# Plain fp32 weight products in the last pairs of a four-layer graph network, with new timetables and dense inputs

## The diff under test

- For pairs 6 and 7 the products with W_gcn and W_att take plain fp32 operands: one fp32 product in place of three fp32r products. ScalarE copies the aggregation whole, and the subtraction on VectorE falls away for them.
- The last pair is handled by graphs in layer 3 as well (its aggregation, statistics, scales, product and residual), where before only layer 4 was, and it was split by graph there.
- The inputs lie so in HBM that each load of a pair of x, of a pair of adj, and of a weight block reads one dense stretch.
- 28 dummies in place of 29, in other places; the constant of the scores is computed after the first transposes and not ahead of all; the split of W_2 is made in two halves.
- New timetables for all engines, and new PSUM banks.

The diff, cut to its core (other places in the timetables, the banks, and a rewriting of `wait(...)` into `wait_ge(...)` are left out; code for the options SCORES_LATER and SUMS_ON_PE, which are off, too):

```diff
 SP_ORDER = {
-    "ldsm": [0],
-    "ldx": [(1, 2), 3, 9, 10, 11, 19, 20, 27],
-    "ldw": [4, 7, 8, 14, 22, 25, 26],
-    "ldwv": [5],
+    "ldx": [(0, 1), 2, 9, 10, 13, 14, 17, 20],
+    "ldsm": [3],
+    "ldwv": [4],
+    "ldw": [5, 6, 7, 21, 22, 23, 24],
...
 PE_ORDER = {
-    "sconst": [0],
-    "turn0": [(1, 2), 4, 12, 14, 27, 29, 58, 62],
-    "score": [3],
-    "w2": [5, 6, 19, 20, 36, 37, 69, 70],
+    "turn0": [(0, 1), 4, 14, 15, 27, 31, 54, 55],
+    "score": [2],
+    "sconst": [3],
+    "w2": [5, 6, 18, 19, 34, 37, 67, 68],
...
-    "agg3": [56, 64, 65, 77, 95, 109, 113, 115],
-    "wgcn": [66, 67, 72, 80, 101, 112, 116, 117],
-    "s4row": [82, 83, 99, 108, 114, 122, 123, (127, 128)],
-    "agg4": [93, 96, 110, 118, 119, 125, 129, (131, 132)],
-    "watt": [111, 120, 121, 124, 126, 130, 133, (134, 135)],
+    "agg3": [66, 69, 78, 79, 95, 109, 113, (115, 117)],
+    "wgcn": [73, 74, 81, 82, 97, 112, 116, (118, 119)],
+    "s4row": [86, 91, 103, 108, 114, 123, 125, (129, 131)],
+    "agg4": [94, 101, 110, 120, 121, 127, 130, (133, 135)],
+    "watt": [111, 122, 124, 126, 128, 132, 134, (136, 137)],
...
-WARM_UPS = {('sconst', 0): 7, ('turn0', 0): 12, ('turn0', 1): 4, ('score', 0): 4, ('turn0', 2): 2}
+WARM_UPS = {('turn0', 0): 16, ('turn0', 1): 2, ('score', 0): 6, ('turn0', 2): 2, ('w2', 0): 2}
+
+SCORES_LATER = 0
+WHOLE_GCN = (6, 7)
+WHOLE_ATT = (6, 7)
+SUMS_ON_PE = ()
...
+        def whole(s, p):
+            return agg_f32[:, WHOLE_GCN.index(p) if s == 3 else len(WHOLE_GCN) + WHOLE_ATT.index(p)]
+
+        def is_whole(s, p):
+            return p in (WHOLE_GCN if s == 3 else WHOLE_ATT)
...
             def load_x(p, lo, hi):
-                sp.dma_start(xs[:, p, lo:hi, :], x[:, p, lo:hi, :])\
+                sp.dma_start(xs[:, p, lo:hi, :], x[p, :, lo:hi, :])\
...
             def agg_hi_copy(s, p, lo, hi):
+                if is_whole(s, p):
+                    act.copy(whole(s, p)[:, :, lo:hi, :], by_chunk(f"agg{s}", p, lo, hi)).then_inc(done[f"agg{s}_hi"], hi - lo)
+                    return
...
+            def weigh_whole(dst, s, p, b, n, first=True):
+                for c in range(chunks):
+                    last = pe.matmul(dst, whole(s, p)[:, c, b, :], wts[:, n, c * feat:(c + 1) * feat], start=(first and c == 0),
+                                     stop=(c == chunks - 1), skip_group_check=True)
+                return last
...
             def wgcn(p, lo, hi):
+                if is_whole(3, p):
+                    pe.wait_ge(done["agg3_hi"], G * p + hi)
+                    for b in range(lo, hi):
+                        last = weigh_whole(by_graph("wgcn", p, b), 3, p, b, WGCN, first=(b == lo))
+                    last.then_inc(done["res3_ps"], hi - lo)
+                    return
...
             def watt(p, lo, hi):
+                if is_whole(4, p):
+                    pe.wait_ge(done["agg4_hi"], G * p + hi)
+                    for b in range(lo, hi):
+                        weigh_whole(of_graph("watt", p, b, 0, feat), 4, p, b, WATT).then_inc(done["res4_ps"], 1)
+                    return
```

More of the change, by code:

```diff
@@ new lines @@
+    "score": [2],
+    "sconst": [3],
[4 rows of a table added]
+    "trT": [12, 13, 26, 28, 48, 49, 85, 88],
+    "tin": [16, 17, 29, 30, 51, 52, 89, 90],
+    "tout": [20, 21, 32, 33, 53, 56, 92, 93],
+    "turn2": [35, 36, 50, 58, 72, 83, 98, 100],
+    "amT": [38, 39, 57, 62, 64, 76, 77, 102],
+    "wL1": [41, 43, 59, 60, 75, 96, 104, 105],
+    "agg2": [45, 46, 61, 65, 80, 99, 106, 107],
+    "late": [63],
+    "agg3": [66, 69, 78, 79, 95, 109, 113, (115, 117)],
+    "wgcn": [73, 74, 81, 82, 97, 112, 116, (118, 119)],
@@ L85 @@
[L85 to L89, removed]
+    "bhi": [10],
[4 rows of a table added]
+    "trans": [21, 22, 41, 43, 60, 70, 110, 114],
+    "trt": [24, 26, 44, 45, 71, 73, 116, 117],
+    "inner": [28, 29, 47, 48, 75, 77, 119, 120],
+    "h2": [50, 51, 67, 69, 89, 90, 129, 131],
+    "h2hi": [53, 56, 74, 79, 95, 118, 132, 133],
@@ new lines @@
+    "amt": [58, 63, 81, 83, 87, 102, 128, 140],
+    "hwagg": [64, 65, 80, 82, 103, 130, 139, 141],
+    "h3": [84, 85, 100, 101, 122, 142, 148, (150, 154)],
+    "a3hi": [88, 94, 105, 106, 126, 144, 151, (156, 157)],
+    "later": [98],
+    "h4": [109, 111, 123, 134, 146, 158, 159, (168, 169)],
+    "th": [112, 121, 135, 143, 152, 161, 165, (171, 175)],
+    "lth": [113, 124, 136, 145, 153, 162, 166, (172, 176)],
+    "e4": [115, 127, 138, 147, 155, 163, 167, (173, 177)],
+    "a4hi": [125, 137, 149, 160, 164, 170, 174, (178, 179)],
@@ L130 @@
+    "ulo": [15],
+    "consts": [17],
+    "blo": [21],
+    "att": [28, 29, 48, 56, 87, 104, 157, 165],
+    "rrow": [31, 32, 55, 60, 89, 105, 162, 169],
+    "deg": [34, 50, 54, 62, 64, 82, 94, 115],
+    "x1": [43, 44, 75, 77, 110, 117, 184, 185],
+    "degmax": [51, 57, 58, 67, 72, 93, 106, 161],
+    "stats2": [52, 61, 78, 79, 120, 121, 186, 188],
+    "rdeg": [53, 74, 91, 97, 98, 99, 134, 166],
[10 rows of a table added]
+    "gpre": [144, 145, 160, 170, 200, 237, 243, (246, 253)],
[10 rows of a table added]
 }
 POOL_ORDER = {
[3 rows of a table removed]
-    "self": [12, 24, 29, 48, 49, 53, 71, 77],
[4 rows of a table removed]
@@ L141 @@
-    "gscale": [27, 40, 41, 47, 59, 81, 86, 88],
-    "resc": [32, 39, 44, 45, 72, 73, 79, 80],
[3 rows of a table removed]
+    "rstd0": [(0, 1), 2, 4, 5, 6, 8, 14, 15],
+    "awsum": [3],
[3 rows of a table added]
+    "self": [13, 25, 36, 39, 44, 54, 75, 76],
[3 rows of a table added]
+    "resc": [33, 48, 55, 56, 57, 77, 83, 94],
+    "gscale": [38, 40, 53, 58, 68, 80, 87, (90, 91)],
[3 rows of a table added]
 }
 BANK = {
-    "score": [0],
+    "score": [2],
     "sconst": [0],
-    "late": [1],
[3 rows of a table removed]
-    "trT": [2, 7, 5, 2, 4, 4, 2, 5],
-    "w10": [(4, 5), (0, 1), (6, 7), (0, 1), (6, 7), (0, 1), (0, 1), (6, 7)],
@@ L157 @@
-    "amT": [5, 5, 3, 1, 0, 4, 2, 7],
[3 rows of a table removed]
[L161 to L164, removed]
+    "late": [4],
[3 rows of a table added]
+    "trT": [4, 5, 2, 6, 2, 3, 6, 6],
+    "w10": [(0, 1), (2, 3), (0, 1), (4, 5), (4, 5), (6, 7), (2, 3), (0, 1)],
+    "amT": [2, 4, 4, 0, 0, 6, 4, 2],
[3 rows of a table added]
+    "wgcn": [3, 6, 5, 6, 4, 2, 1, (0, 1)],
+    "s4row": [7, 6, 0, 3, 7, 1, 1, (0, 5)],
@@ L187, in graph_layers @@
     n_bk = bk.shape[0] // 2
-    assert x.shape[0] == P and width == 512 and len(PE_ORDER["turn0"]) == pairs
+    assert x.shape[1] == P and width == 512 and len(PE_ORDER["turn0"]) == pairs
     out_d = out.rearrange("(q b) n d -> q n b d", b=G)
@@ L344, in load_bias @@
             def load_bias(*_):
-                wait(sp, "bias_zero", 1)
+                sp.wait_ge(done["bias_zero"], 1)
                 sp.dma_start(bias_f32[0:2 * n_bk, :], bk).then_inc(done["bias_in"], 16)
@@ L355, in store @@
             def store(p, lo, hi):
-                wait(sp, "y", G * p + hi)
+                sp.wait_ge(done["y"], G * p + hi)
                 sp.dma_start(out_d[p, :, lo:hi, :], xs[:, p, lo:hi, :]).then_inc(y_stored, 16)
@@ L384, in wlo @@
             def wlo(n, *_):
-                wait(pool, f"wts_hi{n}", 1)
+                pool.wait_ge(done[f"wts_hi{n}"], 1)
                 pool.tensor_tensor(wts_lo[:, n, :], wts[:, n, :], wts_hi[:, n, :].bitcast(F32),
@@ L389, in inv_std @@
             def inv_std(s, p, lo, hi):
-                wait(pool, f"var_eps{s}", G * p + hi)
+                pool.wait_ge(done[f"var_eps{s}"], G * p + hi)
                 pool.tensor_tensor(rstd[:, s, p, lo:hi], var_eps[:, s, p, lo:hi], minus_half[:, 0:hi - lo], ALU.pow)\
@@ L394, in gscale @@
             def gscale(p, lo, hi):
-                wait(pool, "rstd3", G * p + hi)
-                wait(pool, "dh", G * p + hi)
+                pool.wait_ge(done["rstd3"], G * p + hi)
+                pool.wait_ge(done["dh"], G * p + hi)
                 pool.tensor_tensor(gcn_scale[:, p, lo:hi], rstd[:, 3, p, lo:hi], dh[:, p, lo:hi], ALU.mult)\
@@ L414, in selfm @@
             def selfm(p, lo, hi):
-                wait(pool, "rdeg", G * p + hi)
+                pool.wait_ge(done["rdeg"], G * p + hi)
                 wait(pool, "adj_gcn_t", G * (p - RING) + hi)
@@ L420, in resc @@
             def resc(p, lo, hi):
-                wait(pool, "dh", G * p + hi)
-                wait(pool, "deg_max", G * p + hi)
+                pool.wait_ge(done["dh"], G * p + hi)
+                pool.wait_ge(done["deg_max"], G * p + hi)
                 pool.tensor_tensor(gcn_rescale[:, p, lo:hi], dh[:, p, lo:hi], deg_max[:, p, lo:hi], ALU.mult)\
@@ L426, in gt @@
             def gt(p, lo, hi):
-                wait(pool, "self_mean", G * p + hi)
-                wait(pool, "adj_mean_t", G * p + hi)
+                pool.wait_ge(done["self_mean"], G * p + hi)
+                pool.wait_ge(done["adj_mean_t"], G * p + hi)
                 pool.tensor_tensor(adj_gcn_t[:, p, lo:hi, :], adj_mean_t[:, p, lo:hi, :], self_mean[:, p % RING, lo:hi, :],
@@ L432, in al4 @@
```

(176 more changed lines are left out.)

133 lines of the change are left out of this document (60 added, 73 removed), and 98 rows, old and new, of tables (ACT_ORDER, BANK, DVE_ORDER, PE_ORDER).

## What the kernel has to compute

```python
# layer 0: attention with three hops
e = leaky_relu(sj[None, :] + si[:, None] + ab, 0.2)            # sj, si: products of h @ Wv + bv with aw
T = A * exp(e); T = T / (sum(T, -1) + 1e-12)
x = x + relu(h @ Wk[0] + bk[0] + T @ h @ Wk[1] + bk[1] + T @ T @ h @ Wk[2] + bk[2])
# layer 1 (numbered 2 in the kernel): mean aggregation
x = x + relu(concat([h, (A @ h) / max(deg, 1e-6)]) @ W.T)
# layer 2 (3 in the kernel): normalised graph convolution
x = x + relu(dh[:, None] * (A + I) * dh[None, :] @ h @ W_gcn + bias)      # dh = rsqrt(deg + 1)
# layer 3 (4 in the kernel): attention by scores, no relu
s = (h @ w) @ a; E = exp(prelu(tanh((s[:, None] + s[None, :]) / 8) * 8, 0.1)) * A
x = x + (E / sum(E, -1)) * sum(A, -1) @ h @ w
```

## Baseline

| | before |
|---|---|
| time, median of 3 runs | 155.71 us (155.66 to 155.91) |
| the profiled execution's own time | 155.91 us |
| its span | 154.2 us (cores 153.4 to 154.2) |
| TensorE busy | 146.8 us, 95% |
| VectorE busy | 111.2 us, 72% |
| ScalarE busy | 97.4 us, 63% |
| GpSimd busy | 57.7 us, 37% |
| read from HBM, written | 5.65 MB, 2.10 MB |
| granted TensorE clock, mean over the core's span | 0.996 to 0.999 |

### Profiler output for the unedited kernel

How to read it: one execution, slowest core, us unless ns; L and a number is a source line. 1 busy time by engine, 2 the same in 40 slices (tenths; PEclk the granted TensorE clock), 3 DMA queues, 4 the chain that set the end, 5 groups by cost and what they waited for, 6 DMA issues and landing times. The chain is left out here.

```text
span 154.2 us, 3308 instructions; the slowest of 8 cores (153.4 to 154.2 us)
## 1 busy us (share of the span) xinstructions
PE 146.8 (95%) x924; PEld 131.8 (85%) x924; DVE 111.2 (72%) x433; ACT 97.4 (63%) x232; POOL 57.7 (37%) x119
## 2 busy tenths in 40 slices
PE   7999999999999999999999999999999998987991
PEld 7999888888899888888999888888998897987891
DVE  1604864899476368655679978558799899999993
ACT  3306797579793595528764588763896499168920
POOL 3400030163421703946426310190596260625420
PEclk9999999999999999999999999999999999999999
DMA  3899996000000000000000000000000001001263
GB/s 109 180 209 258 293 220 203 4 0 0 4 0 0 4 0 4 0 0 0 2 4 0 2 0 0 4 0 0 0 2 4 0 4 68 4 0 64 74 204 136
DMA packets 6253, 7.94 MB, mean 52 GB/s; under 512 B 726, under 2 KB 4188, under 8 KB 6236
## 3 DMA queue, kind: packets, MB, share of 16 engines
q1 hardware_dynamic: 6092, 7.62, 18.1%
q10 hardware_dynamic: 144, 0.13, 0.2%
HBM read 5.65 MB, written 2.10 MB: 50 GB/s over the span
## 5 line engine op out<-in xcount | busy, mean ns | idle before, releaser
L391 POOL TENSOR_TENSOR rstd<-var_eps,minus_half 128x2 f32<-128x2 f32 (+1 forms) x34 | 23.9, 709 | 64.3 <-DVE var_eps L642 64.2
L463 ACT ACTIVATE h_of<-xs,shift,rstd 128x256 f32<-128x256 f32 x48 | 26.0, 601 | 12.3 <-DVE shift L647 11.9
L631 DVE BATCH_NORM_STATS2 stats<-xs 128x6 f32<-128x256 f32 x64 | 23.4, 412 | 3.6 <-DMA xs<-in_x 3.5
L812 PE MATMUL banks<-wts_hi,agg_hi 128*128 128x256 f32 x64 | 19.0, 297 | 0.6 <-DVE agg_lo L702 0.6
L812 PE MATMUL banks<-wts_hi,agg_lo 128*128 128x256 f32 x64 | 18.0, 281 | 0.0
L812 PE MATMUL banks<-wts_lo,agg_hi 128*128 128x256 f32 x64 | 18.0, 281 | 0.0
L678 DVE SCALAR_TENSOR_TENSOR xs<-banks,xs 128x512 f32<-128x512 f32 x16 | 11.0, 687 | 7.1 <-PE banks L950 4.4
L812 PE MATMUL banks<-wts_hi,h2t_hi 128*128 128x512 f32 x32 | 13.1, 411 | 0.0
L655 DVE TENSOR_TENSOR h0t_lo<-banks,h0t_hi 128x512 fp32r<-128x512 f32 (+1 forms) x9 | 5.6, 630 | 10.3 <-ACT h0t_hi L496 7.4
L812 PEld LDWEIGHTS banks<-wts_hi,agg_hi 128*128 128x128 f32 x64 | 12.1, 189 | 0.9 <-issue 0.8
L812 PE MATMUL banks<-wts_hi,h2t_lo 128*128 128x512 f32 x32 | 12.6, 394 | 0.0
(11 more groups left out here) (113 smaller groups left out, 388.8 us busy)
## 6 DMA issues: line engine op xcount, KB each, us to landing
xs<-in_x SPq DMA_DIRECT2D x7, 256.0 KB, 8.2
wts<-in_w SPq DMA_DIRECT2D x7, 256.0 KB, 6.0
out<-xs SPq DMA_DIRECT2D x7, 256.0 KB, 2.4
adj_sb<-in_adj SPq DMA_DIRECT2D x8, 128.0 KB, 7.7
xs<-in_x SPq DMA_DIRECT2D x2, 128.0 KB, 2.3
wv_t_sb<-in_wv_t SPq DMA_DIRECT2D x1, 256.0 KB, 5.2
w_att_t_sb<-in_w_att_t SPq DMA_DIRECT2D x1, 256.0 KB, 6.1
gcn_bias_row<-in_b_gcn SPq DMA_DIRECT2D x1, 128.0 KB, 7.6
```

What stands on the lines that cost most here:

```text
L391: pool.tensor_tensor(rstd[:, s, p, lo:hi], var_eps[:, s, p, lo:hi], minus_half[:, 0:hi - lo], ALU.pow)\
L463: last = act.activation(h_of[s][:, p % RING, b, :], xs[:, p, b, :], ACT.Relu, bias=shift[:, s, p, b:b + 1], scale=scale[:, p, b:b + 1])
L631: last = dve.bn_stats(stats[:, s, p, b, :], xs[:, p, b, :])
L812: last = pe.matmul(dst, left[:, c, b, :], right(c), start=(first and c == 0 and i == 0), stop=(closes and c == chunks - 1 and i == 2), ski ...
```

## Forecast, written ahead of the run

TensorE was taken to set the time nearly everywhere, with VectorE setting its pace near the end. From 155.7 us, plus 2.2 for plain products, minus 3.0 near the end and 1.2 at the start: 153.7 us, range 151.6 to 155.8.

## Measured

Run time went down by 1.2%.

The changed kernel took 153.88 us (median of 4 runs, 153.60 to 154.14) against 155.69 us for the kernel before (155.45 to 155.91), a ratio of 0.988 with a 95% interval of 0.986 to 0.991. It is 1.8 us faster, and 153.7 us was forecast.

The account below looks back on a forecast made before the run.

Parts of the forecast that it names:

- The start, counted as 1.2 us: Ahead of the first transpose: 16 dummies for 19 and the score constant moved begin it some 2 us earlier; 1.2 us counted.
- a clock that may rise later: At the start: with late weights, a later clock rise could keep half of the some 2 us won before the first transpose.
- The plain products and the last stretch: Pairs 6 and 7 and the kernel's end: TensorE pays 2.2 us for plain products; less VectorE work wins 3 us.
- The 2.2 us: TensorE's added work: four changed pair products at 0.5 to 0.65 us each, from 2.08 us plain against 1.43 us fp32r.
- the stretches named: 120 to 130 and 135 to 140 us: VectorE holds TensorE up; most of 2.07 us idle time to be won.
- the 1 us of the last path: Path from an aggregation to its product at the end: without the subtractions, about 1 us won.
- a net 0.8 us: All but the start: 3.0 us won in the last stretch against 2.2 us paid for plain products.
- The dense loads, counted as nothing: Input loads: worth nothing, since TensorE doesn't wait for them in the middle.
- A slower end through new stalls in the middle: Middle, no idle time before: new order stalls TensorE, 2.2 us not paid back, about 156.8 us; chance of slower 0.18.

## Review

### Why the prediction was right

**The main cause is the start.** The score constant, six tiny records of one column, stood between seven dummies and twelve. With that pause TensorE stayed at half pace until 8.7 to 10.5 us on all eight cores of the kernel before, by its trace. With the constant moved behind the score products, and the seven and twelve dummies joined, and no other part of the change but the dense inputs, the pace rose at 4.0 to 6.9 us and the kernel took 154.00 us, 1.7 us below the kernel before; the changed kernel took 153.88 us. The changed kernel with the old start put back took 155.37 us. So the start is worth 1.7 us in the old timetables and 1.5 us in the new ones, of 1.8 us in all.

**The start, counted as 1.2 us: the right place, under-sized, and by the wrong reason in part.** The prediction saw the first transpose stand behind dummies although its input was ready, and took 19 dummies made 16 for the gain, less half for "a clock that may rise later". It rose earlier instead. In one execution of the kernel with dense inputs, the same twelve dummies took 2.94 us on core 0 and 5.05 us on core 7, and the first product with W_2 began at 11.8 and at 14.3 us. The time is that of the slowest core, so the late one counted. Cutting dummies was not needed: the run that kept all 29 gained as much. On the slowest cores the first transpose did begin 2.6 us earlier (10.65 and 8.02 us) and the first product with W_2 only 1.3 us (14.60 and 13.26 us), but what kept the other half was no clock: the score constant and two more dummies now stand between the two.

**A wait at the start that the prediction did not see.** In the changed kernel TensorE, already at full pace, was idle for 1.45 us on the slowest core before the first transpose. VectorE finished the first pair's normalisation only after the statistics of the second pair, whose load it waited for until 6.43 us. So the latest first product came at 13.26 us, against 12.92 us in the kernel where only the pause was taken away. By these two traces the 0.3 us cancel most of the 0.4 us that the late stages win, which would be why the whole change is hardly faster than the start alone (153.88 against 154.00 us); no run took this wait away by itself.

**The plain products and the last stretch, counted as 3.0 us won against 2.2 us paid: both sides were far too large.** Counted from the end of the work ahead of them to their own end, eight records of plain fp32 take 1.73 us and twelve fp32r products 1.43 us. That is 0.3 us more for a pair, 1.2 us in all, and TensorE's busy time behind the first product with W_2 grew by 0.9 us with the plain products alone and by 1.2 us in the changed kernel. The 2.2 us came from taking eight records of the adjacency products for them, and from setting their 2.08 us, a length that overlaps the end of the work ahead (1.9 us from end to end), against the 1.43 us. On the other side TensorE's idle time fell by 1.35 us and the time behind its last product by 0.3 us, 1.65 us and not 3.0 us: in the stretches named idle time went from 2.07 to 0.90 us and not to nothing, a wait of 0.9 us for VectorE appeared between 110 and 120 us, and of the 1 us of the last path only those 0.3 us came. Plain products alone, in the old timetables, gave 155.64 against 155.73 us, ratio 0.999 (0.998 to 1.0006): 0.9 us paid and 1.0 us won. All but the old start together gave 0.4 us, where a net 0.8 us was forecast.

**The dense loads, counted as nothing: held.** Alone they gave 155.69 against 155.73 us.

**A slower end through new stalls in the middle: hardly came.** From 20 to 110 us TensorE was busy throughout; the one new stall is the 0.9 us above. In the changed kernel the start brought 1.5 us where 1.2 us was forecast, and all the rest 0.4 us where 0.8 us was. That the sum, 153.7 us, comes so close to 153.88 us is luck in part: the two errors have opposite signs, and the 0.8 us was itself the difference of two sizes that were both nearly twice too large.

How far the new timetables alone go is left open. With the subtractions put back into them the kernel took 158.10 us, but one of them I had placed behind 1.64 us of other VectorE work, so that run doesn't price the products. Open too is how short a pause would do no harm: only this one was tried.

The page "FP8 and Floating Point Precision" of the Trainium skill, section "TensorE Precision Notes", gives true fp32 four passes through the array. The rows agree roughly: a plain product of 256 columns is two records that begin 0.22 us apart, 0.43 us, and one fp32r product 0.12 us, a little over a quarter.

### What to carry to other kernels

Dummies that are to bring TensorE to full pace should run without a break; six tiny records among them, in which TensorE counted as busy, cost 1.7 us here. Look at all cores and at the spacing of equal records, not at busy shares or the clock column: the first useful product of the slowest core, and the time from there to the end, split a change into a start and a rest. Compare the cost of products by one measure, such as from end to end; a stand-in and a longer measure made the plain products look nearly twice as dear. Replacing three cheap products by one dearer one pays only where the engine that it relieves holds TensorE up just there; here, alone, it came out even.

### What was unexpected of the hardware

- Cores of one execution part ways at the start. With the pause, and dense inputs, the first product begins at 11.8 to 12.0 us on four cores and 13.8 to 14.3 us on four others, and this stays to the end (spans of 151.2 to 151.4 and 153.2 to 153.7 us).
- TensorE counts as busy for all of the microsecond from 5 to 6 us, in which only five records were in flight, three of them tiny; the clock column reads 1.00 there as well. Neither tells of the pace.
